# Attention in a four-layer kernel: the softmax stages one group nearer to the value product, one more score buffer, one fewer transposed buffer

### What is the reference?

```python
h = group_norm(x, gn_scale, gn_bias)
hf = h.reshape(B, N, C)                    # N = 4096, C = 128
q = hf @ wq + bq
k = hf @ wk + bk
v = hf @ wv + bv
w_ = jnp.einsum('bqd,bkd->bqk', q, k) * C ** (-0.5)
w_ = jax.nn.softmax(w_, axis=2)
o = jnp.einsum('bqk,bkd->bqd', w_, v)
o = o @ wo + bo
return x + o.reshape(B, H, W, C)
```

### What was edited?

LEAD goes from 32 to 28, so scores are made 28 steps ahead of the value product. The stages behind them, exponential, rounding, subtraction and transpose, stand 4 steps later in the lists too, so their distance to the scores stays and their distance to the value product is one group less. The buffer pr has seven groups in place of six, and turned has three in place of four, with the waits that guard them; the memory in sum is the same. The jobs for k and q of the next image are placed by LEAD and move 4 steps later as well; those for v do not move.

```diff
-        LEAD = 32
+        LEAD = 28
...
-        pr = P.sb("pr", [128, 6, 2, 1024])
+        pr = P.sb("pr", [128, 7, 2, 1024])
...
-        turned = P.sb("turned", [128, 4, 2, 2, 8, 128], F16)
+        turned = P.sb("turned", [128, 3, 2, 2, 8, 128], F16)
...
-            w.wait_ge(p_turned[m % 4], 32 * (m // 4 + 1))
+            w.wait_ge(p_turned[m % 3], 32 * (m // 3 + 1))
...
             def turn(m, half):
-                if m >= 4:
-                    w.wait_ge(pv_done, 4 * (m - 4) + 4)
+                if m >= 3:
+                    w.wait_ge(pv_done, 4 * (m - 3) + 4)
...
-                m, r = divmod(step + 12, 4)
+                m, r = divmod(step + 8, 4)
                 if 0 <= m < GROUPS and r % 2:
                     turn(m, r // 2)
...
-                m, r = divmod(step + 15, 4)
+                m, r = divmod(step + 11, 4)
                 if 0 <= m < GROUPS:
-                    q, unit = r % 2, pr[:, m % 6, r % 2, :]
+                    q, unit = r % 2, pr[:, m % 7, r % 2, :]
...
-                    if m >= 6:
-                        low_halves(w, m - 6, q)
+                    if m >= 7:
+                        low_halves(w, m - 7, q)
...
-                m, r = divmod(step + 12, 4)
+                m, r = divmod(step + 8, 4)
                 if 0 <= m < GROUPS and r < 2 and on_vector(m, r):
...
-                m, r = divmod(step + 13, 4)
+                m, r = divmod(step + 9, 4)
                 if 0 <= m < GROUPS and r < 2 and not on_vector(m, r):
```

More of the change, by code:

```diff
@@ L614, in layer1 @@
         reach = psO[:, 0, 256:259]
-        p_turned = P.slots("p_turned", 4)
+        p_turned = P.slots("p_turned", 3)
         S_free = P.slots("S_free", 5)
@@ L749, in turn @@
                     low_halves(w, m, 1)
-                e.dma_start(turned[:, m % 4, half].rearrange("p q k n -> p (q k) n"), halves[:, m % 2, half].rearrange("p q n -> p (q n)"), transpose=True).then_inc(p_turned[m % 4], 16)
+                e.dma_start(turned[:, m % 3, half].rearrange("p q k n -> p (q k) n"), halves[:, m % 2, half].rearrange("p q n -> p (q n)"), transpose=True).then_inc(p_turned[m % 3], 16)
             for step in steps:
@@ L861, in tensor @@
                         kt, at_k = 2 * j + k, 2 * (j % 4) + k
-                        hi, lo = turned[:, m % 4, 0, :, at_k, :], turned[:, m % 4, 1, :, at_k, :]
+                        hi, lo = turned[:, m % 3, 0, :, at_k, :], turned[:, m % 3, 1, :, at_k, :]
                         e.matmul(out, vh[:, kt, :], hi, start=(j == 0 and k == 0), stop=False)
@@ L1073, in vector @@
                     w.wait_ge(S_full, u + 1)
-                    if m >= 6:
-                        low_halves(w, m - 6, q)
-                    e.tensor_tensor_reduce(pr[:, m % 6, q, 512 * (kc % 2):512 * (kc % 2) + 512], psS[:, bk, :], zero[:].broadcast_to([128, 512]), 1.0, -3.0e38,
+                    if m >= 7:
+                        low_halves(w, m - 7, q)
+                    e.tensor_tensor_reduce(pr[:, m % 7, q, 512 * (kc % 2):512 * (kc % 2) + 512], psS[:, bk, :], zero[:].broadcast_to([128, 512]), 1.0, -3.0e38,
                                            ALU.add, ALU.max, s[:, q, kc:kc + 1]).then_inc(S_free[bk], 1)
@@ L1082, in vector @@
                         e.tensor_scalar(s[:, :, 9:10], s[:, :, 8:9], cols[:, 19:20], LIFT, ALU.mult, ALU.add).then_inc(maxed, 1)
-                m, r = divmod(step + 12, 4)
+                m, r = divmod(step + 8, 4)
                 if 0 <= m < GROUPS and r < 2 and on_vector(m, r):
                     w.wait_ge(p_hi, 2 * m + r + 1)
-                    e.tensor_tensor(halves[:, m % 2, 1, r, :], pr[:, m % 6, r, :], halves[:, m % 2, 0, r, :], ALU.subtract).then_inc(p_lo_dve, 1)
+                    e.tensor_tensor(halves[:, m % 2, 1, r, :], pr[:, m % 7, r, :], halves[:, m % 2, 0, r, :], ALU.subtract).then_inc(p_lo_dve, 1)
                 if step % 16 == 3 and step > 16:
@@ L1111, in gpsimd @@
                         e.tensor_tensor(nl[:, z % 2, :], xc[:, i], f32(nh[:, z % 2, :]), ALU.subtract).then_inc(lo_done, 1)
-                m, r = divmod(step + 13, 4)
+                m, r = divmod(step + 9, 4)
                 if 0 <= m < GROUPS and r < 2 and not on_vector(m, r):
                     w.wait_ge(p_hi, 2 * m + r + 1)
-                    e.tensor_tensor(halves[:, m % 2, 1, r, :], pr[:, m % 6, r, :], halves[:, m % 2, 0, r, :], ALU.subtract).then_inc(p_lo_pool, 1)
+                    e.tensor_tensor(halves[:, m % 2, 1, r, :], pr[:, m % 7, r, :], halves[:, m % 2, 0, r, :], ALU.subtract).then_inc(p_lo_pool, 1)
                 if step % 16 == 3 and step > 16:
```

### What does the profiler show before the change?

How to read it: one execution, slowest core, us unless ns; L and a number is a source line. 1 busy time by engine, 2 the same in 40 slices (tenths; PEclk the granted TensorE clock), 3 DMA queues, 4 the chain that set the end, 5 groups by cost and what they waited for, 6 DMA issues and landing times. The chain is left out here.

```text
span 3543.0 us, 62862 instructions
## 1 busy us (share of the span) xinstructions
PE 3125.9 (88%) x20468; PEld 2106.2 (59%) x20468; DVE 2760.9 (78%) x6707; ACT 2604.6 (74%) x4733; POOL 2162.9 (61%) x2044
## 2 busy tenths in 40 slices
PE   6999999589998999899998999877998857788898
PEld 5777777366665666566665666655766623333348
DVE  5899998466776667767776767587899979998888
ACT  4778887378787878877887878768776567776754
POOL 5788887165555655565565556552023458887885
PEclk8999999699999999999999999998999956878789
DMA  8777775189996999889996999952344455666559
GB/s 218 201 199 202 199 200 137 30 154 199 194 192 112 198 198 197 151 158 196 199 192 119 183 192 197 190 147 85 125 176 160 165 180 165 191 196 198 169 187 290
DMA packets 1327542, 623.51 MB, mean 176 GB/s; under 512 B 1105521, under 2 KB 1207537, under 8 KB 1326449
## 3 DMA queue, kind: packets, MB, share of 16 engines
q1 hardware_dynamic: 1296448, 551.83, 69.3%
q0 software_dynamic: 29184, 67.27, 7.2%
q10 hardware_dynamic: 1584, 0.40, 0.1%
HBM read 184.48 MB, written 113.25 MB: 84 GB/s over the span
## 5 line engine op out<-in xcount | busy, mean ns | idle before, releaser
L1115 POOL TENSOR_TENSOR l_halves<-l_pr,l_halves 128x1024 f16<-128x1024 f32 x384 | 815.7, 2133 | 538.2 <-ACT l_halves L948 521.7
L1076 DVE CUSTOM_DVE_ANT_0 l_pr<-l_S,l_zero 128x512 f32<-128x512 f32 x1024 | 665.1, 685 | 113.7 <-PE l_S L781 96.7
L948 ACT ACTIVATE l_halves<-l_pr 128x1024 f16<-128x1024 f32 x512 | 515.3, 1048 | 242.7 <-DMA l_turned<-l_halves 241.9
L943 ACT ACTIVATE l_pr<-l_pr,l_st,l_cols 128x1024 f32<-128x1024 f32 x512 | 628.1, 1227 | 4.2 <-DVE l_st L1082 4.2
L863 PE MATMUL l_O<-l_turned,l_vh 128*128 128x256 f16 x2048 | 562.1, 274 | 2.5 <-DMA l_turned<-l_halves 2.4
L864 PE MATMUL l_O<-l_turned,l_vl 128*128 128x256 f16 x2048 | 562.0, 274 | 0.0
L865 PE MATMUL l_O<-l_turned,l_vh 128*128 128x256 f16 x2048 | 561.8, 274 | 0.0
L779 PE MATMUL l_S<-l_kh,l_qh 128*128 128x512 f16 x1024 | 394.9, 386 | 7.6 <-DVE l_st L1076 7.1
L780 PE MATMUL l_S<-l_kh,l_ql 128*128 128x512 f16 x1024 | 393.1, 384 | 0.0
L2196 POOL TENSOR_TENSOR l3b_du<-l3b_dt,l3b_u 128x512 f32<-128x512 f32 x256 | 329.4, 1287 | 103.2 <-DVE l3b_du L2108 83.9
L781 PE MATMUL l_S<-l_kl,l_qh 128*128 128x512 f16 x1024 | 391.6, 382 | 0.0
(11 more groups left out here) (294 smaller groups left out, 7464.0 us busy)
## 6 DMA issues: line engine op xcount, KB each, us to landing
l3b_u<-ub SPq DMA_DIRECT2D x256, 256.0 KB, 3.0
l_kq<-l_hl SPq DMA_DIRECT2D x192, 128.0 KB, 5.5
l_kq<-l_hl POOLq DMA_DIRECT2D x192, 128.0 KB, 4.4
zs<-l_tmp SPq DMA_DIRECT2D x64, 256.0 KB, 3.3
ub<-l3a_u SPq DMA_DIRECT2D x32, 512.0 KB, 3.5
l3b_z<-zs SPq DMA_DIRECT2D x64, 256.0 KB, 3.7
yz<-l3b_z SPq DMA_DIRECT2D x64, 256.0 KB, 3.3
l3b_dt<-yz SPq DMA_DIRECT2D x32, 512.0 KB, 5.6
```

Of the source, the lines that this page charges most:

```text
L943: e.activation(unit, unit, ACT.Exp, bias=s[:, 9:10], scale=cols[:, 18:19], accum_out=s[:, 10 + m % 4:11 + m % 4]).then_inc(exped, 1)
L948: e.activation(halves[:, m % 2, 0, q, :], unit, ACT.Copy).then_inc(p_hi, 1)
L1076: e.tensor_tensor_reduce(pr[:, m % 6, q, 512 * (kc % 2):512 * (kc % 2) + 512], psS[:, bk, :], zero[:].broadcast_to([128, 512]), 1.0, -3.0e ...
L1115: e.tensor_tensor(halves[:, m % 2, 1, r, :], pr[:, m % 6, r, :], halves[:, m % 2, 0, r, :], ALU.subtract).then_inc(p_lo_pool, 1)
```

### How fast was the old version?

| what | value |
|---|---|
| median of 3 runs | 3545.82 us (3545.16 to 3549.94) |
| the profiled execution | 3545.16 us, span 3543.0 us |
| layer 1 in the span, transposes | first at 713.9 us, last at 2293.7 us |
| TensorE busy, whole span | 3125.9 us (88%) |
| TensorE busy from 800 to 1000 us | 191.0 of 200 us, granted clock 0.99 |
| ScalarE busy from 800 to 1000 us | 158.2 of 200 us |
| VectorE busy from 800 to 1000 us | 139.4 of 200 us |
| GpSimd busy from 800 to 1000 us | 114.5 of 200 us |
| DMA share from 800 to 1000 us | 1.10 (packets of one engine overlap) |

### What happened to the run time?

New time over old: 1.0081, so slower.

The changed kernel takes 3576.93 us (median of 4 runs, 3575.83 to 3577.03) against 3547.88 us for the kernel before in the same comparison: 29 us more, ratio 1.0081, 95% interval 1.0063 to 1.0098. The profiled execution has a span of 3576.7 us against 3543.0 us.

A forecast was written before the change was run, and what follows sets the result against it. The prediction took TensorE, nearly full in attention layer 1, as the bound. New waits of 90 us less 37, 30 and 10 us gave 13 us more, hence 3558 us, range 3515 to 3605.

The forecast's parts named there:

- The reserve lost: Low transposes in layer 1: 5.2 us of reserve go, leaving about zero, and minus 1.4 us at the next one.
- The 90 us of new waits: TensorE in layer 1: if each of the 64 pairs of row blocks waits 1.4 us, 90 us are added.
- The output waits given back: TensorE in layer 1: the 37.5 us of waits for the evicted output go, as ScalarE's stream reaches it one group earlier.
- The 30 us from the normalised operand: TensorE in layer 1: some 30 of the 53.6 us of waits for the normalised operand go.
- The 10 us from the seventh score buffer: Layer 1: the seventh score buffer lifts VectorE's 13.7 us of waits for buffers; a few us saved, 10 in the sum.

### Why was the prediction right about the direction, and where its steps failed?

The forecast was 3558 us, slower than before, because the probabilities would reach TensorE with no time to spare. Measured: 3577 us, 29 us slower.

**The main cause.** The change moves the subtraction and the low transpose of one group in four, the last of a pair of row blocks, behind the jobs of the finished output: on VectorE behind the residual add, in the queue behind the store. At the same time it takes away the reserve that would have hidden this. With all of the output's jobs moved along by the same 4 steps, so that they and the softmax stages stand in the order of before in every list, the changed kernel takes 3554.4 us (ratio 1.0019, 1.0007 to 1.0031): the order is worth 22 of the 29 us. With only the residual add and the store put behind the subtraction and the transpose, it takes 3548.5 us (ratio 0.9998, 0.9984 to 1.0012), and the whole loss is gone. The same two moves make the kernel before slower in sum (ratio 1.0025). The buffers don't make the loss: with the shift alone and the buffers of before, 3576.5 us.

How the order costs the time is shown in part. Where it was restored, TensorE's waits fell by 23 to 24 us, but only 9 to 12 us of that were waits for transposed probabilities; 11 us were waits for VectorE to free a score bank. VectorE's idle time at the residual add (194.2 us over the layer) isn't the cost by itself, since it was 199.6 us before and 208.9 us with all of the output's jobs moved along. The late subtraction seems to weigh more than the store: with the low transposes freed of their subtractions and the store left in front, the kernel took 3550.0 us; with the store alone put behind the transpose, 3610.6 us. And with VectorE's subtraction alone made 2 steps earlier it took 3611.1 us, as VectorE then idled 288.4 us for ScalarE's rounding.

**The reserve lost.** It was said that 5.2 us of reserve go and that nothing is left. Right: the low transposes were issued 8.8 to 10.1 us ahead of their product, and are issued 4.5 to 5.6 us ahead, with 4.7 us to land. TensorE's wait for them rises from 2.4 to 73.6 us.

**The 90 us of new waits.** This step failed in its mechanism, and that the size was near (73.6) is luck. The forecast had one wait of 1.4 us for each of the 64 pairs, at the first group of a pair (4G), whose low transpose stood behind the store before. But the change moves the transposes past the store, so that another group stands behind it: 18.6 us fall at 4G, 0.3 us a pair, and 43.1 us at the last group (4G+3), which the forecast put at about zero. The lists should have been written down anew, step by step, with the jobs that don't move. VectorE's subtraction was counted behind its score evictions alone; what it really stands behind is the residual add, where VectorE idles 194.2 us over the layer, 3.17 us in one pair looked at in the trace.

**The output waits given back.** Right: 38.0 us before, 0.8 us after. Where all of the output's jobs moved along, the loss of distance is left nearly by itself: 59 us more of waiting for transposed probabilities stand against 35 us less for the output, 4 us less for the normalised operand and 14 us less for the others, and the kernel is 7.7 us slower than before.

**The 30 us from the normalised operand.** This step failed, and it is the largest of the terms that were mis-sized. The forecast had some 30 of 53.6 us go and gave no reason for it. The wait is 51.8 us. Where GpSimd waits ahead of these jobs, it waits for VectorE's part of them, 115.7 us before and 117.0 us after, and that wait didn't shrink.

**The 10 us from the seventh score buffer.** Failed as well. VectorE's wait for a score buffer did go from 13.7 us to nothing, but the seventh buffer isn't the reason, since with six buffers and the new distance it is gone too. TensorE doesn't gain by the buffer either: that kernel takes the same time within 1 us.

With the measured terms the sum is 71 us more for transposed probabilities, 37 less for the output, 2 less for the normalised operand, and 3 less for the rest: 29 us, the difference measured. The forecast's own sum was 13 us: a term of 90 that was 19 too large for a reason that wasn't the real one, and terms of 30 and 10 of which next to nothing came. The direction and the range held with errors of both signs, and part of that is luck.

**The buffers.** That three transposed buffers are harmless holds only at the new distance. At the old one, three of them (with seven score buffers) cost 84 us (ratio 1.024), through a wait of ScalarE for the transposes (330.9 us against 241.9) that delays the eviction of the output. And half of the shift, with the old buffers, is as fast as before or a little faster (ratio 0.9983, 0.9968 to 0.9999), so the loss isn't in proportion to the shift. With half of it the order still holds, some reserve is left (10.7 us of waits for transposed probabilities), and VectorE hardly idles at the residual add (14.0 us); the runs don't part these three.

The Trainium skill ("TensorE: Matmul & The Clock Gate", section "Architectural detail: the array is 16× 32×32, not 1× 128×128") says that the queues of ScalarE and VectorE are strictly first in, first out. The trace agrees: in one pair of the changed kernel VectorE idled at the residual add until 1297.45 us of the trace, while the data of the subtraction that stands behind it had been ready since 1295.57 us.

What stays open: how the 29 us divide between the late subtraction, the low transpose behind the store and the score banks that VectorE frees late; whether the two moves have a gain of their own in the changed kernel (in the kernel before they took 19 us off the waits for the normalised operand and the score banks, and put 22 us on the wait for the evicted output); and how the 61 to 65 us of waits for transposed probabilities that are left with the order mended divide between the stages.

### What carries over to other kernels?

When one chain of jobs is moved in lists that run in order, write down for each engine and queue which jobs that do not move it now passes; here the jobs of the finished output, passed by one group in four, cost 22 us of the 29, and putting two of them, the residual add and the store, behind again gave back 28. Moving one job alone made it worse twice (3610.6 and 3611.1 us). Measure the reserve between a producer's landing and its consumer for each position in the period, since the one with the least sets the wait, and count on another position having the least after the move. When a control run comes out even, look at its single waits: gains and losses can cancel in it. A freed wait elsewhere is worth what it is on the bottleneck engine's list of waits, and only if the trace shows that the late party is the one that moves.

### What was not expected of the hardware?

Nothing of the chip itself surprised; the behaviour of the lists did. One buffer fewer at the old distance (three in place of four) cost 84 us although TensorE waited only 3.5 us for that buffer's data: the cost surfaced as 76.1 us at the evicted output, two hand-overs away. And moving a subtraction two steps earlier, work that is 1.7 us long, made VectorE idle 288.4 us for ScalarE and the kernel 34 us slower than the change.
